# Local attention: who takes the maximum out of the scores, and where the exponentials read

**Profiler page.** One profiled execution on the slowest core, in us unless ns is written; L12 is line 12 of the kernel. 1 busy time (PEld: TensorE's weight loads), 2 busy tenths in 40 slices (PEclk: granted clock), 3 DMA queues, 4 the chain that ended last, 5 costly groups with the idle time before them and its releaser, 6 DMA issues. The chain is left out here.

```text
span 9038.9 us, 153236 instructions
## 1 busy us (share of the span) xinstructions
PE 7822.3 (87%) x53946; PEld 5545.3 (61%) x53946; DVE 6543.7 (72%) x12980; ACT 5590.6 (62%) x9939; POOL 1518.1 (17%) x1289
## 2 busy tenths in 40 slices
PE   6788777999897888888879999588888888889998
PEld 5666666666674544444457776466665666666666
DVE  7999999677566999999943333777764666666776
ACT  5777777788445888888824443255552555527885
POOL 0000000000121000100001111244440433310002
PEclk8889889999999999999989999799999999999999
DMA  1000000000000222222210000000000000000000
GB/s 32 0 0 0 0 0 0 2 0 0 10 0 17 77 77 77 81 81 82 86 62 0 0 0 2 7 1 0 0 0 11 0 0 0 0 4 6 0 0 22
DMA packets 54916, 166.39 MB, mean 18 GB/s; under 512 B 8362, under 2 KB 32000, under 8 KB 38016
## 3 DMA queue, kind: packets, MB, share of 16 engines
q1 hardware_dynamic: 54784, 164.65, 5.2%
HBM read 156.21 MB, written 8.42 MB: 18 GB/s over the span
## 5 line engine op out<-in xcount | busy, mean ns | idle before, releaser
L1990 ACT ACTIVATE l1a_bond<-l1a_bond,l1a_pos 128x512 f32<-128x512 f32 x1024 | 655.8, 718 | 139.7 <-DVE l1a_bond L1721 138.8
L857 ACT ACTIVATE l1f_hT<-l1f_pH,l1f_b 128x512 f32<-128x512 f32 x512 | 351.8, 687 | 503.9 <-PE l1f_pH L776 495.5
L395 DVE TENSOR_TENSOR_SCAN l0a_state<-l0a_decay,l0a_drive 128x1024 f32<-128x1024 f32 x256 | 584.3, 2282 | 34.0 <-ACT l0a_decay L581 34.0
L1721 DVE TENSOR_TENSOR l1a_bond<-l1a_a_bond,l1a_b_bond_in 128x2048 f32<-128x2048 f32 x256 | 585.0, 2285 | 22.6 <-DVE l1a_prod L1682 12.5
L711 DVE SCALAR_TENSOR_TENSOR l1f_r<-l1f_pY,l1f_gates,l1f_r 128x128 f32<-128x128 f32 x512 | 144.2, 345 | 622.6 <-PE l1f_pY L784 622.6
L2497 POOL TENSOR_TENSOR l2t_inv<-l2t_n,minus_half 128x16 f32<-128x16 f32 x128 | 420.0, 3281 | 1041.5 <-DVE l2t_n L2402 1041.2
L1725 DVE TENSOR_TENSOR l1a_dmg<-l1a_a_dmg,l1a_b_dmg 128x2048 f32<-128x2048 f32 x256 | 585.0, 2285 | 0.0
L1809 PEld LDWEIGHTS l1a_p<-l1a_prod,ident 128*128 128x128 f32 x4096 | 471.6, 193 | 165.0 <-DVE l1a_prod L1682 130.3
L494 PE MATMUL l0a_pY<-l0a_prod,ident 128*128 128x256 f32 x2048 | 563.7, 425 | 1.1 <-DVE l0a_prod L400 1.1
L1809 PE MATMUL l1a_p<-l1a_prod,ident 128*128 128x128 f32 x4096 | 489.4, 278 | 74.4 <-DVE l1a_prod L1682 70.0
L575 ACT ACTIVATE l0a_dta<-l0a_dt,l0a_floor,l0a_a_neg 128x255 f32<-128x255 f32 x1024 | 528.4, 590 | 3.6 <-DVEq L352 3.6
(11 more groups left out here) (475 smaller groups left out, 19188.4 us busy)
## 6 DMA issues: line engine op xcount, KB each, us to landing
l1a_window<-val_rows SPq DMA_DIRECT2D x128, 1024.0 KB, 4.7
val_rows<-l1a_val SPq DMA_DIRECT2D x32, 128.0 KB, 1.9
out<-rows SPq DMA_DIRECT2D x1, 4096.0 KB, 15.9
l1f_w<-L_ffn_W SPq DMA_DIRECT2D x1, 2048.0 KB
l2t_wqkv<-L_ffn_wqkv SPq DMA_DIRECT2D x2, 768.0 KB, 4.5
l0a_w_conv<-L_attn_conv_w SPq DMA_DIRECT2D x1, 1024.0 KB, 4.9
l0a_pick<-bc_pick SPq DMA_DIRECT2D x1, 1024.0 KB, 6.9
l0f_w<-L_ffn_w SPq DMA_DIRECT2D x1, 1024.0 KB, 6.6
```

The source lines that it names most:

```text
L395: chain.link(eng.tensor_tensor_scan(out=state[k][:, :, :].rearrange("p g s -> p (g s)"), data0=decay[k][:, :, :].rearrange("p g s -> p (g ...
L1721: eng.tensor_tensor(bond[b % RING][:, :, :, :], windows_of(a_bond, b), b_bond_in[:, half, :, :].unsqueeze(1).to_broadcast([P, BATCH, SEQS, ...
L1990: ins = eng.activation(bond[b % RING][:, j, :, :], bond[b % RING][:, j, :, :], ACT.Gelu, bias=pos[:, k:k + 1])
```

**Starting point.**

- Median of three, us: 9041.93
- Profiled execution: its own time / span, us: 9040.63 / 9038.9
- TensorE matmul busy over the span: 7822.3 us (87%)
- VectorE busy: 6543.7 us (72%)
- ScalarE busy: 5590.6 us (62%)
- Mean granted TensorE clock: 0.948
- The two local attention stages, us from the span's start: 5889 to 6783 and 7012 to 7911
- Granted clock in these two stretches: 1.00 and 0.99

**Reference program.**

```python
q = l2norm(q) * qs; k = l2norm(k) * ksc          # 8 heads of 64
q, k = rotary_xpos(q, k)
bq = q.reshape(b, h, w, 64, d) * 8.0             # windows of 64 rows
bk, bv = look_around(bk), look_around(bv)        # own window and the one before
sim = einsum('bhwid,bhwjd->bhwij', bq, bk)
mask = (i < j) | (i > j + 64) | (j == -1)
attn = softmax(where(mask, -max, sim), axis=-1)
out = einsum('bhwij,bhwjd->bhwid', attn, bv)
x = x + out.reshape(...) @ wo
```

**Patch.** VectorE no longer subtracts: it multiplies the four maxima by -8 into a new small tile `floor`. ScalarE reads the scores from PSUM, one activation for each of the four heads, since the bias is one number for each partition, and computes exp(8 x score + floor). The scores of the next unit now wait for `prob_ready`, which ScalarE raises, instead of the semaphore that VectorE raised (renamed `top_ready`).

```diff
--- before.py
+++ after.py
@@ -2263,6 +2263,7 @@
 
         prob = [S.sb(f"prob{k}", [P, 4, SEQ]) for k in range(2)]
         highest = [S.sb(f"highest{k}", [P, 4]) for k in range(2)]
+        floor = [S.sb(f"floor{k}", [P, 4]) for k in range(2)]
         probT = [S.sb(f"probT{k}", [P, 2, 4 * P]) for k in range(2)]
         rden = [S.sb(f"rden{k}", [P, H]) for k in range(2)]
         o = [S.sb(f"o{k}", [P, L2_INNER]) for k in range(2)]
@@ -2277,10 +2278,10 @@
         HALF_U = U // 2
         FILLS = 6
         (weights_in, tables_ready, fill_in_psum, fill_copied, n2_ready, inv_ready, parts_ready, sum_ready, qk_ready,
-         passed_in_psum, passed_copied, scores_in_psum, below_ready, prob_ready, o_in_psum, o_ready,
+         passed_in_psum, passed_copied, scores_in_psum, top_ready, prob_ready, o_in_psum, o_ready,
          y_added) = (S.sem(s) for s in (
              "weights_in", "tables_ready", "fill_in_psum", "fill_copied", "n2_ready", "inv_ready", "parts_ready",
-             "sum_ready", "qk_ready", "passed_in_psum", "passed_copied", "scores_in_psum", "below_ready", "prob_ready",
+             "sum_ready", "qk_ready", "passed_in_psum", "passed_copied", "scores_in_psum", "top_ready", "prob_ready",
              "o_in_psum", "o_ready", "y_added"))
 
         def blocks(t):
@@ -2442,9 +2443,7 @@
                         K = P + 64 * t
                         eng.wait_ge(scores_in_psum, i * U + (u + 1))
                         chain.link(eng.tensor_reduce(highest[u % 2][:, :], pS[:, :, 0:K], AX.X, ALU.max))
-                        eng.tensor_tensor(prob[u % 2][:, :, keys(t)], pS[:, :, 0:K],
-                                          highest[u % 2][:, :].unsqueeze(2).to_broadcast([P, 4, K]),
-                                          ALU.subtract).then_inc(below_ready, 1)
+                        eng.tensor_scalar(floor[u % 2][:, :], highest[u % 2][:, :], -8.0, None, ALU.mult).then_inc(top_ready, 1)
                         ahead, lane = beside(i, u)
                         if u % HALF_U == 0 and more:
                             front_first(i + 1, 1 - lane)
@@ -2530,7 +2529,7 @@
                         eng.wait_ge(passed_copied, qk_passed + 1)
                     K = P + 64 * t
                     if u or not isinstance(i, int) or i:
-                        eng.wait_ge(below_ready, i * U + u)
+                        eng.wait_ge(prob_ready, i * U + u)
                     for j in range(2):
                         for par in range(2):
                             half = slice(64 * par, 64 * par + 64)
@@ -2730,9 +2729,11 @@
 
                 def turn(i, more, last):
                     for u, (n, t, g) in enumerate(units):
-                        eng.wait_ge(below_ready, i * U + (u + 1))
-                        eng.activation(prob[u % 2][:, :, keys(t)], prob[u % 2][:, :, keys(t)], ACT.Exp, scale=8.0)\
-                           .then_inc(prob_ready, 1)
+                        eng.wait_ge(top_ready, i * U + (u + 1))
+                        for r in range(4):
+                            ins = eng.activation(prob[u % 2][:, r, keys(t)], pS[:, r, 0:P + 64 * t], ACT.Exp,
+                                                 bias=floor[u % 2][:, r:r + 1], scale=8.0)
+                        ins.then_inc(prob_ready, 1)
                         now = steps(u, more, last is not None)
                         for what in now:
                             if what[0] == "prob":
```

**After the run.** Slower: a run takes 6.7% more time than it did.

The kernel became slower by 600 us: a median of 9641.39 us (9634.8 to 9653.27, four executions) against 9041.13 us (9034.77 to 9042.94), a ratio of 1.0667 with a 95% interval of 1.0648 to 1.0685.

A forecast was written before the change was run, and what follows sets the result against it. The prediction took in-order TensorE to bound the local attention stages. To the 9041.13 us before, it added about 410 us of waits and took off perhaps 10 for VectorE: 9440 us, range 9370 to 9520.

The forecast's parts named there:

- the term of the waits: Local attention stages: scores wait for ScalarE's exponentials, delaying transposes by 1.6 us a unit on the mean, about 410 us.
- what was taken off for VectorE: VectorE saves a subtraction of 0.7 to 0.96 us a unit, pays a small product; perhaps 10 us come back.
- the hand-over: Between the end of the exponentials and the start of the next scores on TensorE: some 0.1 us in a unit.
- The length of the exponentials: Four exponentials from PSUM back to back, read from a sister stage: about 1.15 us for 128 elements, 1.33 for 192.
- The way to a faster kernel: VectorE paces the turn: 0.65 us less for each of 256 units, about 8875 us; chance 0.03 of faster by over 0.2%.

**Why the prediction was wrong: the waits were seen, the clock behind them was not.**

The forecast was 9440 us (9370 to 9520), 400 us slower. Measured were 9641 us, 600 slower. The direction and the cause of the waits were right; one term was missing from the sum (260 us) and the term of the waits was too large (59 us after what was taken off for VectorE). The two errors partly cancel, which makes the forecast look closer than its sum was. A unit below is the work for four heads of one row tile, from scores to weighing; there are 256, and four of them are half a turn.

- **The main cause.** TensorE runs in order and has one score buffer. Its next scores now wait until ScalarE has finished the exponentials, which follow ScalarE's last copy of the preceding unit, where they used to wait only for VectorE, which was done long before. The prediction said this. With that one wait moved in the kernel before, and nothing else, the time rose from 9043 to 9537 us: 494 us, against 600 for the whole change.
- **The missing term, and the step that failed.** The prediction priced TensorE's work at its durations before the change, so it put the clock at nothing, without a reason. But with 1.4 to 2.0 us of waiting in each unit the granted clock did not hold. In both local stages it fell from 0.99 or 1.00 to 0.86 on the mean: TensorE ran at 1.2 instead of 2.4 GHz for some 10 us of every 37.5, and in that stretch the projections and the weighing took nearly twice as long (3.61 for 1.98 us, 3.71 for 2.04). Four useless 128x128 products at the end of each unit, 1.06 us long and over before the wait was, kept the clock at 1.00 and made the kernel 260 us faster (9382 us). That is 43% of the loss. No sum of waits contains it. The Trainium skill ("TensorE: Matmul & The Clock Gate", HAM oscillation) describes such a cycle, in which waits between bursts of products let the clock fall and the next burst starts slow. The traces agree in kind: 0.86 without the useless products, 1.00 with them. The waits in the page's example are longer than any here, though: inside the turns TensorE's longest was 2.4 us, and many short ones did the same.
- **The sum of the waits was too large.** The prediction took 1.6 us a unit, 410 us, and gave back 10 for VectorE. At full clock the change costs 341 us, 1.33 us a unit. Most of the difference lies between the end of the exponentials and the transposes of the probabilities, where the prediction put 0.1 us for the hand-over and 1.05 for the scores. The trace with four useless products shows 0.05 us (exponentials end at 7631.54, scores start at 7631.59) and 0.88 us from there to the transposes at 7632.47, which start before the modelled end of the last score product (7632.64). These 0.22 us in 256 units are 56 of the 69 us; where the other 13 went was not traced.
- **The length of the exponentials** was well read from another stage: 1.15 and 1.33 us were taken for four, 1.15 and 1.37 measured. Order and length could be told apart. With only the wait moved, and four useless products a unit to hold the clock at 1.00, the kernel took 9258 us, 218 more than before; the four activations from PSUM, with VectorE's subtraction gone, are the other 124 up to 9382. With the wait left where it was, so that scores and exponentials overlap, and only the exponential of a unit split into four in SBUF, the kernel took 9106 us, 63 more. One activation of 128 elements from PSUM with its bias in a tile took 377 ns, one in SBUF without such a bias 302. The Trainium skill ("ScalarE: Activation LUTs", What ACT_TABLE_LOAD costs) puts about 93 ns on each per-partition pointer operand. The traces agree: in the feed-forward stages of the kernel before, one and the same activation of 512 elements out of PSUM took 687 ns with such a bias and 597 without. So the bias covers all of the 75 ns here, and no price of reading PSUM is seen; no run changed the one without the other for the exponential.
- **What VectorE saved** was rightly held to be worth little. It had 145 us less to do, and its wait for scores grew by 545 us. TensorE's score products had waited 3.7 us in all for it, so the 10 us that the prediction gave back were hardly there to gain.
- **The way to a faster kernel**, in which VectorE set the pace, did not occur. With the subtraction gone VectorE only waited longer.

So the 600 us are 218 for the order, 124 for four exponentials from PSUM behind it, and 260 for the clock. The first two were measured with the clock held up by useless products; how they would share the clock's part is not defined by these runs, since the moved wait alone already costs 279 us of it (9537 against 9258). Why the fall comes in just that unit of the half turn was not tried.

**What to carry to other kernels.**

Before moving a reader of a single PSUM buffer to another engine, ask who the buffer's next writer then waits for and what stands before that reader in its own queue: one moved wait cost 494 us here, and the 145 us of work saved on VectorE turned into waiting. Where a change opens waits on a TensorE that was busy throughout, give the clock a term of its own and a wider range. To measure it, put useless products into the waits, short enough to end before them: if the time falls and the wait still ends last, the difference is the clock's.

**What the runs showed of the hardware.**

- Waits of at most 2.4 us each, with bursts of products between them, went with a granted clock at half for part of each half turn. Where TensorE waited 51 us in all for the exponentials (the kernel before), or 103 (four activations in SBUF), the clock stood at 0.99 to 1.00. With 305 us before the scores (the moved wait alone, mostly 0.89 to 1.47 us at a time) it stood at 0.84 to 0.85, with 435 us (the changed kernel) at 0.86.
- The fall is cheap to prevent: four extra products a unit, 1.06 us, left 178 us of waiting, held the clock at 1.00 and took 260 us off the kernel. Twice as many kept the same clock but ran past the waits and cost 43 us again.
- A 128x128 product of f32 is two records, 0.11 us from start to start: four products took 1.06 us and eight 1.95 to 2.05.
- A bias from a tile made an activation 90 ns longer (687 ns against 597, 512 elements out of PSUM in the kernel before).
